# Eight spare decays a chunk instead of fourteen in a scan kernel with an expert layer behind it

### Which function is being tuned?

```python
# x: (2, 4096, 256).  Two selective scans over the sequence, subtracted, then 8 experts (top 2)
delta = softplus(dt + dt_bias)                       # (b, 512, l), for each of two branches
dA  = exp(einsum('bdl,dn->lbdn', delta, A))          # the decays, 16 states a channel
dBu = einsum('bdl,bnl->lbdn', delta * u, B)
h   = dA_t * h + dBu_t                               # step by step over l
y   = einsum('bdn,bn->bd', h, C_t)
out = einsum('bdl,od->blo', gated(y1 - y2), out_proj_w)
x = x + out
# then: h = gelu(tokens @ W1.T + B1); o = h @ W2.T + B2; out += combine * o, over 8 experts
```

### Which lines change?

The table `AHEAD` gives one spare decay each after units 4, 5, 6, 9, 12 and 21 and two after unit 13. The spares after units 0, 11 and 29 and the second ones after units 5, 9 and 21 go; these six decays of a chunk are written with those of the next unit, behind the burst, into a PSUM bank. `decay_slots` deals the banks out anew, since tiles without a spare take the three banks in turn. Nothing else differs.

```diff
-AHEAD = {0: 1, 4: 1, 5: 2, 6: 1, 9: 2, 11: 1, 12: 1, 13: 2, 21: 2, 29: 1}
+AHEAD = {4: 1, 5: 1, 6: 1, 9: 1, 12: 1, 13: 2, 21: 1}
```

### What did one profiled run look like?

The page is one execution under the profiler, slowest core; times in us unless marked ns, Lnnn a source line. Parts: engine busy times, 40 slices in busy tenths (PEclk is TensorE's granted clock), DMA queues, the critical chain, the costliest instruction groups (busy, mean ns, idle before and its releaser), DMA issues.

```text
span 4338.3 us, 54162 instructions
## 1 busy us (share of the span) xinstructions
PE 3778.1 (87%) x13386; PEld 1895.7 (44%) x13386; DVE 3953.8 (91%) x4111; ACT 3068.4 (71%) x4793; POOL 3777.5 (87%) x1676
## 2 busy tenths in 40 slices
PE   5889888888889888988889888888888988889889
PEld 2444444444434434444444444344444444434356
DVE  6999999999999999999999999999999999999951
ACT  4777767677777767777677777767777776777753
POOL 4999989998999899989899998999899989999940
PEclk7989899889998889889889998999999888989999
DMA  5454444545445363453645444454544445354450
GB/s 145 107 135 113 116 118 124 140 106 136 107 110 144 102 156 104 112 132 105 148 106 139 110 113 118 128 141 110 135 108 123 121 116 144 103 131 118 112 171 5
DMA packets 210633, 521.88 MB, mean 120 GB/s; under 512 B 45914, under 2 KB 73186, under 8 KB 210116
## 3 DMA queue, kind: packets, MB, share of 16 engines
q1 hardware_dynamic: 209860, 516.58, 46.9%
q10 hardware_dynamic: 384, 1.05, 0.1%
HBM read 235.26 MB, written 11.67 MB: 57 GB/s over the span
## 4 chain that ended last, share of the span: by engine, by line
PE 34%; DVE 29%; issue 20%; ACT 10%; SPq 2%; POOL 2%; DMA 1%; DVEq 1%; ACTq 0%; POOLq 0%
DVE ring L934 19%; PE bank L489 10%; PE bank L498 10%; PE ybank L471 4%; PE bank L533 3%; DVE ring L917 3%; PE bank L443 3%; DVE acc L962 2%; SPq L1252 2%; DVE bank L896 2%; ACT dA L738 2%; POOL ring L1144 1%; PE bank L481 1%; DVE bank L907 1%; ACT g L751 1%
## 5 line engine op out<-in xcount | busy, mean ns | idle before, releaser
L1144 POOL TENSOR_TENSOR ring<-ring,BC 128x1024 f32<-128x1024 f32 x1024 | 2301.1, 2267 | 301.6 <-DVE ring L934 300.3
L934 DVE TENSOR_TENSOR_SCAN ring<-dA,h,ring 128x512 f32<-128x512 f32 x1824 | 2207.2, 1264 | 112.6 <-ACT dA L738 80.2
L738 ACT ACTIVATE dA<-rep,Asc 128x512 f32<-128x512 f32 x1827 | 1216.0, 686 | 665.3 <-DVE ring L934 642.8
L1132 POOL TENSOR_TENSOR ring<-rep,BC 128x2048 f32<-128x2048 f32 x289 | 1355.1, 4689 | 71.9 <-DMA BC<-bc_rows 48.7
L498 PE MATMUL bank<-w2b,g 128*128 128x256 f32 x4128 | 1125.7, 434 | 167.6 <-ACT g L751 73.6
L489 PE MATMUL bank<-tT,w1b 128*128 128x512 f32 x2064 | 1046.3, 649 | 118.4 <-DVE u L899 69.5
L498 PEld LDWEIGHTS bank<-w2b,g 128*128 128x128 f32 x4128 | 890.1, 221 | 497.6 <-issue 232.7
L489 PEld LDWEIGHTS bank<-tT,w1b 128*128 128x128 f32 x2064 | 393.2, 203 | 752.2 <-issue 618.2
L471 PE MATMUL ybank<-ring,sel 128*32 128x512 f32 x4096 | 606.4, 639 | 81.7 <-DVE zs L943 40.9
L745 ACT ACTIVATE g<-bank,b 128x512 f32<-128x512 f32 x532 | 351.2, 682 | 309.8 <-PE bank L489 307.8
L917 DVE TENSOR_TENSOR ring<-rep,bank 128x2048 f32<-128x2048 f32 x225 | 509.3, 2263 | 35.8 <-PE bank L481 25.2
(11 more groups left out here) (126 smaller groups left out, 2684.3 us busy)
## 6 DMA issues: line engine op xcount, KB each, us to landing
rep<-dd SPq DMA_DIRECT2D x2056, 128.0 KB, 2.3
BC<-bc_rows SPq DMA_DIRECT2D x268, 256.0 KB, 7.5
w1b<-in_w SPq DMA_DIRECT2D x129, 512.0 KB, 4.3
w2b<-in_w SPq DMA_DIRECT2D x129, 512.0 KB, 3.5
xln<-in_x SPq DMA_DIRECT2D x18, 512.0 KB, 5.5
out<-acc SPq DMA_DIRECT2D x18, 512.0 KB, 5.7
x<-in_x SPq DMA_DIRECT2D x17, 512.0 KB, 6.2
ring<-in_w SPq DMA_DIRECT2D x10, 512.0 KB, 9.8
```

Source lines behind the costliest of these rows:

```text
L738: act.activation(dA[DA_SLOT[i]][:, :], rep[:, un // UG % 2, jj, 0, :], ACT.Exp, scale=Asc[:, a:a + 1]).then_inc(dA_done, 1)
L934: dve.tensor_tensor_scan(s, dA[DA_SLOT[i]][:, :], s, h[:, k, i:i + 1], ALU.mult, ALU.add).then_inc(scan_done, 1)
L1132: pool.tensor_tensor(states(pu, 0, N4), rep[:, un // UG % 2, :, 1, :], row, ALU.mult).then_inc(b_pool, 1)
L1144: pool.tensor_tensor(products(pu, 2 * half, 2), states(pu, 2 * half, 2), row, ALU.mult).then_inc(hc_done, 1)
```

### How long did it take before?

| | before |
|---|---|
| median of 3 runs | 4330.91 us (4329.68 to 4331.19) |
| the profiled execution, its own time | 4340.14 us |
| its span in the profile | 4338.3 us |
| TensorE (PE) busy | 3778.1 us, 87% |
| VectorE (DVE) busy | 3953.8 us, 91% |
| ScalarE (ACT) busy | 3068.4 us, 71% |
| GpSimd (POOL) busy | 3777.5 us, 87% |
| chain that ended last, largest shares | PE 34%, DVE 29%, issue 20%, ACT 10% |

### Faster or slower?

New time over old: 0.9919, so faster.

| | before | after |
|---|---|---|
| median of 5 runs | 4331.19 us (4329.68 to 4339.12) | 4299.89 us (4288.00 to 4305.38) |
| ratio to before | | 0.9919, 95% interval 0.9907 to 0.9931 |
| span of the profiled execution | 4338.3 us | 4301.1 us |
| VectorE busy / idle | 3953.8 / 384.5 us | 3825.8 / 475.3 us |
| GpSimd busy | 3777.5 us | 3695.3 us |

The kernel is faster by 0.8%, about 31 us. These are the page's costliest groups after the change (busy us, mean ns of one | idle before, releaser).

The account below looks back on a forecast made before the run. VectorE, 91% busy, was taken to set the pace, with GpSimd close behind. Per chunk 1.8 + 0.5 - 0.5 - 0.6 = 1.2 us, about 20 us in 16 chunks, gave 4311 us, range 4272 to 4343 us.

Parts of the forecast that it names:

- The cause: Scans reading a spare: 2396 ns on average against 1264 ns from PSUM, the 1.13 us excess read as waiting for GpSimd.
- Price each spare by its place, against the wait that replaces it: Six spares priced in one chunk: scan's extra cost against waiting for the decay behind its burst; 1.2 us a chunk gained.
- The ceiling: VectorE's scans: six spares fewer in each of 16 chunks, 96 x 1.13, take at most 109 us off VectorE.
- The gain of the costly three: Per chunk: unit 21's second spare 1.8 us gained, unit 11's 0.5 us gained, unit 29's 0.5 us lost.
- GpSimd's stretching: GpSimd's instructions should lose some stretching too; named but not counted, no size given.
- The loss of the cheap three: Unit 0's spare and second ones of units 5 and 9: 0.2 us new waiting each, 0.6 us a chunk.
- The way to the other side: Waits behind gelu bursts and late experts' work lose 1.3 us a chunk, about 4352 us; slower by over 0.2%: 0.18.

### Why was the prediction right in its sum, and where two sizes were off?

The time was forecast at 4311 us, 20 us faster, as the likeliest case; it came to 4299.89 us, 31 us faster.

**The cause.** A scan that takes its decays from a spare in SBUF has two large inputs in SBUF, and when GpSimd is inside an instruction there, the scan waits for its end. Such scans cost 1.13 us more on average than the 1.264 us of one that reads PSUM. Six a chunk fewer, with cheaper ones among those that stay, took 136 us off VectorE; 91 us of it came back as idle time, 73.5 us of that as waits for ScalarE's decays and 30 us ahead of the experts' additions (other waits became shorter). The rest, 37 us, is the gain of the profiled execution. That this happens by GpSimd was forecast from one mean; the runs show it. All 176 of the long ones in the kernel before began inside a GpSimd product and ended 1.07 to 1.09 us after it, while 1450 scans from PSUM that began inside one took at most 1.29 us. With GpSimd's products with C cut to an eighth of their columns, ten of 14 spare scans a chunk took the plain 1.26 us, and with eight spares all of them did (1258 to 1266 ns); those two kernels, with 14 and with 8 spares, took the same time (4248.39 and 4248.72 us), as 140 us less of held-up scans met 143 us more waiting for decays. It fits the Trainium skill, SBUF — State Buffer, section "Who interferes with whom", by which a VectorE instruction with two SBUF inputs contends with a GpSimd instruction that reads SBUF, and the later one fully blocks. The traces agree in both directions: one scan issued inside a product with B took 3.16 us and ended 1.08 us after it, and the pair of GpSimd instructions behind it took 5.22 us instead of 4.36.

**Price each spare by its place, against the wait that replaces it.** This step held. A spare is named by the unit after which it is written, a wait by the unit whose scan or addition waits. With only the spares of units 11 and 29 and the second of unit 21 removed, the kernel took 4288.40 us, 1.1% less than before (ratio 0.9864 to 0.9916). With only the other three removed it took 4359.12 us, 0.5% more (1.0029 to 1.0063). The whole change is the sum of a gain of about 50 us (the costly three) and a loss of about 20 us (the cheap three).

**The ceiling was too low.** The prediction had six spares fewer a chunk take at most 109 us off VectorE. The six had cost 6.83 us a chunk, 109 us, but the eight that stay became cheaper by 1.7 us a chunk as well, 27 us, which the prediction left out.

**The gain of the costly three was mis-sized.** It was put at 1.8 us for unit 21, 0.5 us for unit 11 and -0.5 us for unit 29, 1.8 us a chunk in all. With those three alone removed it was 50 / 16 = 3.1 us a chunk. The prices came from one chunk, where the spare of unit 11 cost 1.9 us; over 16 chunks it was 2.62 us. The trace of that kernel gives the other side: the wait in its place was 1.03 us (1.48 us in the full change), so 1.6 us came of it. For unit 29 a wait of 1.59 us took the place of 1.42 us: a loss of 0.2, not 0.5. Unit 21 gave 1.83 us and cost 0.25 us ahead of unit 23's addition. Those three are 3.0 us. The rest has both signs: the other spares cost 0.9 us more there, and the remaining waits for decays and ahead of additions shrank by 1.1 us. GpSimd's stretching, which the prediction named and didn't count, fell by 69 us in the full change, while its waiting for scans grew by 54 us (301.6 to 355.5 us); what it was worth isn't shown.

**The loss of the cheap three was mis-sized too.** It was put at 0.6 us a chunk. With those three alone removed it was 20 / 16 = 1.3 us. They were nearly free (0.96 us a chunk together) but not idle. Without them VectorE waits 1.0 us for a decay at unit 1 and 0.7 us at unit 7, where it waited for none, and 1.4 and 1.0 us more at units 8 and 9. Unit 11's addition, which waits for ScalarE (`acc`, L668), waits 1.0 us more. Some other waits became shorter, and the spares that stay cheaper by 1.5 us.

**The way to the other side** was that waits of about 1 us behind each of four gelu bursts (units 0, 5, 9 and 29), with the experts' work pushed back, would make the kernel slower. Waits of this size came: 0.78 us behind unit 0, 1.88 us more in the units behind the one of unit 5, 1.59 us behind unit 29, none for a decay behind unit 9. The cheap three alone did make the kernel slower, and unit 29 lost a little. The spares of units 11 and 21 outweighed them.

The two errors had opposite signs by luck (1.3 us too little gain, 0.7 us too little loss), which is why the sum came nearer than its terms. The split of the 50 us among units 11, 21 and 29 is read from a trace; they weren't run one by one. Why the same removals bring more waiting when GpSimd's products are short (143 us more for decays, where the full change has 73.5 us more) stays open too.

### What carries over to other kernels?

A buffer that only serves to run ahead has a price of its own when it lies in SBUF and GpSimd is busy: the consumer may wait there longer than for the late producer. Take the duration of each such instruction by its place in the schedule, over all rounds of the loop, set it beside the wait that would replace it, and keep the cheap ones: here the three costly spares alone gave 50 us when removed, and the three cheap ones were worth 20 us where they stood. A mean over all of them (1.13 us) would have called them equal. The price belongs to the schedule and not to the place alone: with GpSimd's products with C cut short, the second spares of units 5 and 9, which had cost 0.8 and 0.0 us, cost 2.7 us each, as they now met products with B.

### What did the runs show of the hardware?

The price isn't a slower scan but the rest of the other engine's instruction, so its length counts. With GpSimd's products with C cut to 465 ns no scan from a spare began inside one and was held up by it; the 64 that began inside a product with B (about 4.5 us) took up to 4.17 us, and all others at most 1.27 us. With one of the two large inputs in PSUM, the scan wasn't held up at all: 1450 such scans began inside a GpSimd product and took at most 1.29 us. A product with B that had waited behind a spare scan showed it in its own record: 5.46 us at 1799.93 us in the kernel before, where its like after the change, with no spare scan ahead of it, took 4.54 us.

```profile
1799.93 5.46 POOL L1132 TENSOR_TENSOR ring<-rep,BC 128x2048 f32<-128x2048 f32 x1
```
```profile
1785.95 4.54 POOL L1132 TENSOR_TENSOR ring<-rep,BC 128x2048 f32<-128x2048 f32 x1
```

The busy time of an engine thus holds waiting: with the change VectorE's fell by 128 us and GpSimd's by 82 us, though each runs as many instructions as before (4111 and 1676).
